# A PSUM accumulator taken from the shared pool, a seventh probabilities tile, block-wise transposes and a new order of jobs in an eight-core attention, FFN and RWKV kernel

### What is the reference?

```python
x = L0_attn_a_x                                   # (4, 1024, 128), float32
x = x + attn_a(layernorm(x), ...)                 # causal attention
x = x + ffn(layernorm(x), W1, b1, W2, b2)
x = x + attn_b(layernorm(x), ...)                 # RWKV mixing, a scan over time
x = x + ffn(layernorm(x), W1, b1, W2, b2)

# attn_a: 16 heads, content part of 8 and rope part of 32 in each head
kv_c = x @ W_kv
kv_c = kv_c * rsqrt(mean(kv_c * kv_c) + EPS) * g_kv
q_c = x @ W_q
q = concat([heads(q_c @ W_qdec), rope(heads(q_c @ W_qrope))])
k = concat([heads(kv_c @ W_kdec), rope(heads(x @ W_krope))])
attn = softmax(where(causal, q @ k.T * scale, -inf))
out = (attn @ heads(kv_c @ W_vdec)) @ W_o

# ffn: weights rounded to their ternary values
h = gelu(x @ ternary(W1).T + b1)                  # 128 -> 512
out = h @ ternary(W2).T + b2                      # 512 -> 128

# attn_b
xm = x * time_mix + shifted(x) * (1 - time_mix)
k, v, r = exp(min(xm @ Wk.T, 60)), xm @ Wv.T, xm @ Wr.T
out = (sigmoid(r) * (scan(k * v) / scan(k))) @ Wo.T
```

### What does the change do?

- The `acc` bank goes and the shared pool has eight banks. The `values` jobs of one stage take a bank of the pool: the first one takes it, ScalarE's copy to `oT` frees it.
- The ring of probability tiles has seven tiles in place of six.
- The transposes of a layer norm's result (`turn`) wait block by block, each for its own block of `xn`, where all waited for the last block.
- The product that puts the FFN's second bias into its bank is a job of its own, `ffn_bias`, which the table can place; `ffn_out` adds to that bank.
- The table of jobs is replaced as a whole, with another order and other banks.

```diff
--- before.py
+++ after.py
@@ -39,7 +39,7 @@
 FF = 4 * C
 NF = FF // P
 K_CLAMP, K_EPS = 60.0, 1e-16
-NBANK, P_RING = 7, 6
+NBANK, P_RING = 8, 7
 NUNIT, MOVED = 4 * G, 2 * G
 K_MOVED = MOVED + G
 UNIT_ORDER = [0, 1, 2, 3, MOVED, 4, 5, MOVED + 1, 6, MOVED + 2, 7, MOVED + 3, *range(K_MOVED, NUNIT)]
@@ -60,6 +60,8 @@
 PIECES = [(s, h, i, k) for s, (c, g) in enumerate(STAGES) for h in range(HG)
           for i in range(QB * c, QB * (c + 1)) for k in range(i // HB + 1)]
 NPIECE = len(PIECES)
+VALUES_END = [FIRST_STEP[s + 1] // 2 for s in range(NSTAGE)]
+VALUES_START = [0] + VALUES_END[:-1]
 PIECE_END = [max(n for n, x in enumerate(PIECES) if x[0] == s) + 1 for s in range(NSTAGE)]
 
 UNITS = [(0, HB), (HB, QB), (HB + QB, QB)]
@@ -86,69 +88,70 @@
 
 NTERMS = 3
 JOB_TABLE = """
...
-join:10 ln:ffn1_0 step:60@3 step:61@0 piece:112@1 piece:113@6 piece:114@2 abs split:10 values:27 ln_apply:ffn1_0 scales acc:8 maximum:10@4 values:28
-values:29 step:62@5 step:63@3 mix_weights step:64@0 step:65@1 step:66@6 step:67@5 step:68@2 piece:115@3 piece:116@0 values:30 abs_sum@1 piece:117@4
...
-gelu:0:1:0 piece:133@4 maximum:11@1 piece:134@3 piece:135@6 piece:136@5 gelu:0:1:1 hidden:0:1:0@2 hidden:0:1:1@0 hidden:0:1:2@4 split:11 piece:137@3
...
-step:156@2 out:14@1 step:157@4 step:158@0 step:159@5 scan:1 values:75 acc:15 values:76 values:77 values:78 values:79 gelu_table ratio:1 out:15@6
...
-ffn_add:2:1 ffn_out:2:1@3 ln:rwkv_2 ln_apply:rwkv_2 clamp:2 turn:rwkv_2@2 rk:2@4 store:1 store:2 rv:2@0 turned:rwkv_2 exp_k:2 tanh:2 rr:2@5
-hidden:1:2:0@6 hidden:1:2:1@1 rwkv_out:2@3 hidden:1:2:2@2 hidden:1:2:3@4 gelu_table:2 gelu:1:2:0 gelu:1:2:1 gelu:1:2:2 gelu:1:2:3 turned:ffn2_2
-ffn_out:1:2@0 gelu:2:2:0 kv_mul:2 turn:ffn2_2@5 scan:2 hidden:2:2:0@6 hidden:2:2:1@1 hidden:2:2:2@3 ratio:2 rwkv_add:2 ln:ffn2_2 ln_apply:ffn2_2
-ffn_add:1:2 ffn_add:2:2 gelu:2:2:1 hidden:2:2:3@2 gelu:2:2:2 gelu:2:2:3 ffn_out:2:2@4
...
+step:60@6 step:61@4 step:62@1 split:10 acc:8 abs_sum@3 piece:115@2 piece:116@0 values:29 values:30@6 piece:117@4 step:63@7 step:64@1 turn:ffn1_0@2
...
+join:12 hidden:0:1:0@2 gelu:0:1:0 gelu:0:1:1 piece:144@4 piece:145@7 hidden:0:1:1@5 piece:146@1 acc:9 hidden:0:1:2@3 out:8@2 split:11 maximum:11@4
...
+values:79 scan:1 out:14@3 out:15@2 heads:3@7 project:3@0 ffn_bias:2:1@1 ffn_bias:1:2@5 ratio:1 ffn_bias:2:2@4 rwkv_add:1 turn:ffn2_1@6 turn:ffn1_2@3
+turned:ffn2_1 turned:ffn1_2 hidden:2:1:0@2 gelu_table hidden:2:1:1@7 hidden:2:1:2@0 hidden:2:1:3@6 ln:ffn2_1 ln_apply:ffn2_1 gelu:2:1:0 ffn_out:2:1
+normalise:13 normalise:14 hidden:1:2:0@3 hidden:1:2:1@2 normalise:15 gelu:2:1:1 gelu:2:1:2 project_add:3 hidden:1:2:2@7 hidden:1:2:3@0 ln:ffn1_2
+gelu:2:1:3 gelu:1:2:0 store:1 gelu:1:2:1 store:2 turned:rwkv_2 turn:rwkv_2@6 ln_apply:ffn1_2 ffn_add:2:1 rk:2@1 ln:rwkv_2 ln_apply:rwkv_2 rr:2@3
+exp_k:2 rv:2@2 clamp:2 tanh:2 gelu:1:2:2 gelu:1:2:3 kv_mul:2 scan:2 ratio:2 turned:ffn2_2 rwkv_out:2@6 rwkv_add:2 ln:ffn2_2 ln_apply:ffn2_2
+ffn_out:1:2 gelu:2:2:0 gelu_table:2 ffn_add:1:2 gelu:2:2:1 gelu:2:2:2 turn:ffn2_2@1 hidden:2:2:0@2 ffn_add:2:2 hidden:2:2:1@3 hidden:2:2:2@7
+hidden:2:2:3@0 gelu:2:2:3 ffn_out:2:2
 """
 
 
@@ -157,7 +160,8 @@
 
 
 
-    order, where, had = [], {}, [0] * NBANK
+
+    order, where, had, given = [], {}, [0] * NBANK, [0] * NBANK
     for text in JOB_TABLE.split():
         text, _, bank = text.partition("@")
         kind, *at = text.split(":")
@@ -165,21 +169,24 @@
         order.append(job)
         if bank:
             had[int(bank)] += 1
-            where[job] = (int(bank), had[int(bank)])
+            given[int(bank)] += kind != "values"
+            where[job] = (int(bank), had[int(bank)], given[int(bank)])
     return order, where
 
 
 READ_BY = dict(
     raw="rotate", restack="stacked", turn="turned", qT="qT_copy", kv="kv_mean", kvT="kvT_copy", content="content_low",
     v="v_copy", maximum="split", out="normalise", heads="heads_copy", project="project_add", abs_sum="scales", hidden="gelu",
-    ffn_out="ffn_add", rk="clamp", rv="kv_mul", rr="tanh", rwkv_out="rwkv_add")
+    ffn_bias="ffn_add", rk="clamp", rv="kv_mul", rr="tanh", rwkv_out="rwkv_add")
 
 
 ORDER, WHERE = make_order()
 LN = {job[1]: n for n, job in enumerate(j for j in ORDER if j[0] == "ln")}
 LN_NAMES = list(LN)
+XN_BEFORE, UNIT_BLOCKS = {}, (4, 2, 2)
+for name in LN_NAMES:
+    XN_BEFORE[name] = sum(4 if done.startswith("pro") else UNIT_BLOCKS[int(done[-1])] for done in XN_BEFORE)
 FFNS = [job[1:] for job in ORDER if job[0] == "ffn_out"]
-VALUES_END = [FIRST_STEP[s + 1] // 2 for s in range(NSTAGE)]
 
 
 def ln_rows(name):
@@ -287,7 +294,6 @@
         def bank(name):
             return ctx.enter_context(nc.psum_tensor(name, [P, H], F32))
 
-        acc = bank("acc")
         shared = [bank(f"shared{i}") for i in range(NBANK)]
 
         x_in = [sem(f"x{k}_in") for k in range(2)]
@@ -302,7 +308,7 @@
         pool_set = sem("pool_set")
         full_ = [sem(f"full{i}") for i in range(NBANK)]
         read_ = [sem(f"read{i}") for i in range(NBANK)]
-        ln_step = sem("ln_step")
+        ln_step, xn_ready = sem("ln_step"), sem("xn_ready")
         rstd_ready = sem("rstd_ready")
         kv_step, kv_power = sem("kv_step"), sem("kv_power")
         cont_rounded = sem("cont_rounded")
@@ -311,7 +317,7 @@
         half_turned, rope_turned = sem("half_turned"), sem("rope_turned")
         max_joined, max_rounded = sem("max_joined"), sem("max_rounded")
         pv_done = sem("pv_done")
-        acc_out, rsum_ready = sem("acc_out"), sem("rsum_ready")
+        rsum_ready = sem("rsum_ready")
         col_step, mix_ready, abs_ready = sem("col_step"), sem("mix_ready"), sem("abs_ready")
         scale_step, tern_step = sem("scale_step"), sem("tern_step")
         edge_moved, exp_done = sem("edge_moved"), sem("exp_done")
@@ -321,12 +327,12 @@
         stored = sem("stored")
 
         def full(eng, *use):
-            b, n = WHERE[use]
+            b, _, n = WHERE[use]
             eng.wait_ge(full_[b], n)
             return shared[b]
 
         def read(eng, *use):
-            b, n = WHERE[use]
+            b, n, _ = WHERE[use]
             eng.wait_ge(read_[b], n)
 
         def freed(ins, *use):
@@ -378,7 +384,7 @@
                 for c in range(start // QB, (start + n) // QB):
                     read(eng, "project", c)
             elif kind.startswith("rwkv"):
-                read(eng, "ffn_out", int(u), 1)
+                read(eng, "ffn_bias", int(u), 1)
             else:
                 read(eng, "rwkv_out", int(u))
 
@@ -400,10 +406,10 @@
                 ins.then_inc(full_[WHERE[use][0]], 1)
 
             def turn(name):
-                pe.wait_ge(ln_step, 4 * LN[name] + 4)
                 ps = take("turn", name)
                 n = ln_rows(name).stop - ln_rows(name).start
                 for i in range(n):
+                    pe.wait_ge(xn_ready, XN_BEFORE[name] + i + 1)
                     ins = nc.tensor.transpose(ps[:, i * P:(i + 1) * P], xn[:, i, :], ident)
                 give(ins, "turn", name)
 
@@ -519,8 +525,7 @@
                 s, j, _ = STEPS[2 * n]
                 c, g = STAGES[s]
                 lo = max(j - QB * c, 0) * P
-                if j == 0 and s > 0:
-                    pe.wait_ge(acc_out, s)
+                acc = take("values", n) if j == 0 else shared[WHERE["values", VALUES_START[s]][0]]
                 if n == 0:
                     read(pe, "v", 0)
                 if j == HB and c == NCHUNK // 2 and s % G == 0:
@@ -536,7 +541,7 @@
                 ins.then_inc(pv_done, 1)
 
             def turn_out(s):
-                pe.wait_ge(acc_out, s + 1)
+                read(pe, "values", VALUES_START[s])
                 ps = take("out", s)
                 for i in range(QB):
                     ins = nc.tensor.transpose(ps[:, i * P:(i + 1) * P], oT[:, i * P:(i + 1) * P], ident)
@@ -571,18 +576,23 @@
                 src = xf[FFNS.index((u, w)) % 2][:, 0:W]
                 give(nc.tensor.matmul(ps[:, 0:W], w1[:, f * P:(f + 1) * P], src, start=True, stop=True), "hidden", u, w, f)
 
-            def ffn_out(u, w):
-
-                ps = take("ffn_out", u, w)
+            def ffn_bias(u, w):
+
+                ps = take("ffn_bias", u, w)
                 blocks = [slice(i * P, (i + 1) * P) for i in range(UNITS[u][1])]
                 nc.tensor.matmul(ps[:, 0:widths[u]].rearrange("p (i c) -> p i c", c=P), ones[0:1, :],
                                  b2_row.unsqueeze(1).broadcast_to([1, len(blocks), P]), start=True, stop=False)
+
+            def ffn_out(u, w):
+
+                ps = shared[WHERE["ffn_bias", u, w][0]]
+                blocks = [slice(i * P, (i + 1) * P) for i in range(UNITS[u][1])]
                 for f in range(NF):
                     read(pe, "hidden", u, w, f)
                     for cols in blocks:
                         ins = nc.tensor.matmul(ps[:, cols], hid[:, f, cols], w2[:, f * P:(f + 1) * P],
```

(60 more changed lines are left out.)

44 lines of the change are left out of this document (35 added, 9 removed).

### What does the profiler show before the change?

How to read it: one execution, slowest core, us unless ns; L and a number is a source line. 1 busy time by engine, 2 the same in 40 slices (tenths; PEclk the granted TensorE clock), 3 DMA queues, 4 the chain that set the end, 5 groups by cost and what they waited for, 6 DMA issues and landing times. The chain is left out here.

```text
span 294.8 us, 5045 instructions; the slowest of 8 cores (286.8 to 294.8 us)
## 1 busy us (share of the span) xinstructions
PE 256.2 (87%) x1652; PEld 163.0 (55%) x1652; DVE 194.8 (66%) x589; ACT 161.0 (55%) x323; POOL 106.2 (36%) x124
## 2 busy tenths in 40 slices
PE   0798998769799799999999699999999999495696
PEld 0423644335455456667766277766667765273574
DVE  2245699799878878888888337867896771302730
ACT  2154989665436346656656355546877576322412
POOL 3196589994232860642169600000000030000300
PEclk9996999988999799999999699999999999657759
DMA  7440358389570284789100000000000000000001
GB/s 217 128 66 10 62 82 118 62 128 130 70 108 18 85 117 48 111 111 126 53 3 0 1 0 3 1 3 1 2 0 3 1 4 0 2 0 0 0 0 38
DMA packets 6633, 14.11 MB, mean 48 GB/s; under 512 B 1706, under 2 KB 2602, under 8 KB 6602
## 3 DMA queue, kind: packets, MB, share of 16 engines
q0 software_dynamic: 3344, 8.43, 20.6%
q1 hardware_dynamic: 2688, 4.40, 6.8%
q10 hardware_dynamic: 576, 0.97, 1.1%
HBM read 3.95 MB, written 0.26 MB: 14 GB/s over the span
## 5 line engine op out<-in xcount | busy, mean ns | idle before, releaser
L736 ACT ACTIVATE probs<-shared 128x512 f32<-128x512 f32 (+1 forms) x160 | 79.9, 561 | 51.4 <-PE shared L513 19.8
L912 DVE CUSTOM_DVE_ANT_0 shared<-shared,future_strip 128x128 f32<-128x128 f32 (+3 forms) x128 | 61.1, 502 | 16.6 <-PE shared L488 16.1
L508 PE MATMUL shared<-q,k 123*128 123x256 f32 x320 | 60.3, 307 | 3.5 <-DMA q<-m_parts 2.7
L488 PE MATMUL shared<-k,q 121*128 121x512 f32 (+2 forms) x192 | 61.6, 400 | 1.5 <-ACT qkvT L680 0.8
L508 PEld LDWEIGHTS shared<-q,k 123*128 123x128 f32 x320 | 47.4, 191 | 14.9 <-issue 6.8
L915 DVE TENSOR_REDUCE mx<-shared 128x1 f32<-128x512 f32 x64 | 44.0, 687 | 9.3 <-PE shared L488 8.7
L1072 POOL TENSOR_TENSOR rstd<-var_eps,half_neg 128x2 f32<-128x2 f32 (+1 forms) x10 | 8.8, 881 | 97.3 <-DVE var_eps L842 97.3
L533 PE MATMUL acc<-probs,v_all 128*32 128x256 f32 (+1 forms) x640 | 42.5, 370 | 0.7 <-ACT probs L736 0.7
L488 PEld LDWEIGHTS shared<-k,q 121*128 121x128 f32 x192 | 33.0, 194 | 17.6 <-issue 11.0
L533 PEld LDWEIGHTS acc<-probs,v_all 128*32 128x32 f32 x640 | 15.7, 110 | 18.4 <-issue 10.2
L467 PE MATMUL shared<-rope,pick 128*96 128x512 f32 x64 | 21.2, 462 | 4.4 <-DVE rope L894 1.7
(11 more groups left out here) (141 smaller groups left out, 369.4 us busy)
## 6 DMA issues: line engine op xcount, KB each, us to landing
q<-rope POOLq DMA_DIRECT2D x12, 256.0 KB, 5.6
k<-rope POOLq DMA_DIRECT2D x6, 256.0 KB, 7.5
k<-probs POOLq DMA_DIRECT2D x6, 256.0 KB, 6.2
table<-rope_table SPq DMA_DIRECT2D x2, 512.0 KB, 6.1
q<-cont SPq DMA_DIRECT2D x12, 64.0 KB
k<-cont SPq DMA_DIRECT2D x12, 64.0 KB
q<-cont POOLq DMA_DIRECT2D x12, 64.0 KB, 7.3
k<-cont POOLq DMA_DIRECT2D x12, 64.0 KB, 7.2
```

What stands on the lines that cost most here:

```text
L488: give(nc.tensor.matmul(ps[:, 0:wide], q_stack[i // HB][0:FLAG_ROW + 1, HG * g + h, i % HB * P:(i % HB + 1) * P], k_stack[kh][0:FLAG_ROW + ...
L508: ins = nc.tensor.matmul(ps[:, hh * Q:(hh + 1) * Q], k_stack[j // HB][0:NROW, h, j % HB * P:(j % HB + 1) * P], q_stack[c * Q // H][0:NROW, ...
L736: freed(nc.scalar.activation(dst, src, ACT.Exp, scale=SCALE), "step", n)
L912: ins = nc.vector.tensor_tensor_reduce(ps, ps, future_strip[:, H - width:H], 1.0, NEVER, ALU.add, ALU.max, accum_out=dst)
```

### How long did it take before?

| what | value |
|---|---|
| median of 3 runs | 297.08 us (296.37 to 297.10) |
| profiled execution, its own time | 296.84 us |
| span of its slowest core (core 0) | 294.8 us, mean granted clock of TensorE 0.919 |
| spans of all cores | 286.8 to 294.8 us, clocks 0.952 to 0.919 |
| PE busy | 256.2 us (87%), 1652 matmuls |
| DVE, ACT, POOL busy | 194.8, 161.0, 106.2 us |
| PE busy, 0 to 40 us | 29.27 of 40 us |
| PE busy, 40 to 90 us | 42.71 of 50 us |
| PE busy, 90 to 150 us | 56.68 of 60 us |
| PE busy, 150 to 210 us | 57.27 of 60 us |
| PE busy, 210 to 250 us | 38.98 of 40 us |
| PE busy, 250 to 275 us; 275 to 295 us | 16.93 of 25 us; 14.40 of 20 us |

### What was predicted before the run?

The prediction took the tensor engine as the bound; middle -5.4, tail -1.5 and transposes -1 gave -7.9 us, less 3 for new waits, leaving about 292.2 us, 8 in 10 between 286.5 and 298.5.

### Faster or slower?

The edit saved 4.0% of the run time.

The changed kernel takes 286.94 us in the median (283.94 to 290.38), where the kernel before took 297.09 us beside it: 0.9597 of the time, 95% interval 0.9545 to 0.9649, some 12 us faster by that ratio. The forecast was 292.2 us.

A forecast was written before the change was run, and what follows sets the result against it.

The forecast's parts named there:

- The first 100 us: Start of the kernel: no gain but a share of the transposes' -1 us; in the slower case, waits of about 7 us.
- new waits: Whole kernel: 3 us taken off the gain for waits that a wholly new order brings.
- The tail: Behind the attention: early bias products, moved hidden jobs and a longer chain to the mixed tile net about -1.5 us.
- the early bias products: Tail: bias products between last hidden product and FFN product, 0.69 and 1.22 us; done early, they take 1.7 us off.
- The moved hidden jobs: Tail: four hidden jobs of the other FFN (3.8 us) move into the 2.94 us layer-norm wait before the last mixing unit.
- the value product behind the gate product: Tail: two matmuls of 1.06 us lengthen the chain to the mixed tile by some 1.7 us; the next turn waits less.
- The first hidden job: Middle: its 2.66 us wait for rounded FFN weights goes, and 2.7 us from the clock: 5.4 us together.
- Split waits of the transposes: Block-wise transposes take a few tenths from each of some five exposed turns, front included: -1 us.
- the added bank and the seventh tile: Accumulator's bank in the pool and seventh probability tile: about nothing.
- The risk named for the other side: Some 5 us idle before the last mixed tile halve the last FFN's clock, 3.5 us; early waits 7 us: 300 us; slower 0.20.

### Why the prediction had the sign right and the size wrong

The kernel got faster, as forecast, but by 4.0% and not by 1.6%. The cause of the gain is the new order of jobs. It shortens TensorE's idle time and the time at half clock that goes with it, in two places above all. Counted against the old order on the new buffers, the new order of the first third alone gives 4.8 us and that of the tail alone 6.1 us. The whole new order gives 13.6 us; the 3 us or so that are left for the stages between are inside the intervals of these ratios. The 1.7 us by which the new buffers slow the old order go off that, which leaves the 12 us. The new buffers alone give nothing: with eight banks, seven tiles and split waits, but the old order, the kernel took 1.0056 times (1.0022 to 1.0090) what the kernel before takes.

**The first 100 us: the term that was missing.** The prediction had no gain there beyond a few tenths for transposes, and took 3 us off the whole gain for new waits. This is its largest error. The new order up to the 68th score piece, with the old order behind, took 0.9893 of the time before, 4.8 us less than the old order on the same structure, and reached the last `values` product 6.9 us earlier. The trace of the kernel before shows the spot: at about 97 us on core 0 PE waited 1.27 us for ScalarE's copy of the accumulator and 0.91 us for the DMA of the row maxima, and then each of the eight cores had a stretch at half clock. In 14 us around that spot PE was busy for 11.46 us at clock 0.88 on core 0 (11.37 to 11.57 us on all cores); in the new order it is busy for 13.93 us at clock 1.00 on core 0, and for 13.28 to 13.94 us on all, with clock 0.74 on one core and 0.99 or 1.00 on seven. No single wait of that stretch was over 1.3 us on any core, and the clock fell on all eight. The Trainium skill, "TensorE: Matmul & The Clock Gate", section "A second HAM failure mode: psum-queue depth-cycling", tells of another kernel in which TensorE idles briefly between groups of matmuls, often enough to make the clock go back and forth; the trace agrees. I had looked at the longest single wait and at averages over 50 and 60 us, where 85 and 94% busy read as "bounded by TensorE"; what PE idled in those stretches was open to a better order, and its cost was raised by the clock. The lead does not show whole in the slowest core: in the changed kernel four of the eight cores still wait 1.3 to 2.8 us for the row maxima at about 80 us, three of them with a stretch at half clock, and have done 30 per cent of their matmuls 5 to 13 us later than the other four.

**The tail: the right job, sized by its own length.** The prediction counted the early bias products as 1.7 us of products taken off the path, and the tail as -1.5 us, a figure it did not add up from its parts. Early bias products alone, in the otherwise old order on the new buffers, cut the tail from 42.4 to 37.3 us and the time from 1.0056 to 0.9857 of that before, 5.9 us, or 4.2 us against the kernel before itself. The products are not taken out of the tail, they move within it: of the 5.1 us by which it is shorter, 1.7 us are idle time, 2.9 us half clock, and only 0.6 us busy time counted at full clock. Put ahead of the first transposes, the bias products fill most of a wait of 2.5 us; 0.60 us is left. Timeline of PE on core 0 of the kernel before, with the bias products late:

```profile
256.90 0.69 PE L407 MATMUL shared<-consts,xn 128*128 128x128 f32 x2 [2.52 <-DVE xn L852]
258.06 3.78 PE L572 MATMUL shared<-xf_even,w_sb 128*128 128x256 f32 x8 [0.47 <-ACT xf_even L665]
261.77 1.22 PE L578 MATMUL shared<-w_late,ones 1*128 1x256 f32 x2
262.92 3.57 PE L583 MATMUL shared<-w_sb,hid 128*128 128x128 f32 x16
```

Its first FFN product takes 3.57 us there, at half clock, and 2.25 us on core 0 with early bias products. But in the kernel before this is so on two cores of eight; on the six others that product took 2.05 us. With the bias products late and the transposes' waits undivided in the new order it took 2.05 us on six cores too, and the tail was still 42.6 us for 37.2 us, with the clock lost later in the tail. So the first FFN product is not where most of the clock comes back. In time this last pair differs by 0.7% only, inside the intervals: what early bias products are worth in the new order is seen in the tail and not resolved by the times. In the profiled execution before, the tail was 38.3 us on six cores and 44.4 us on two, and these two were the slowest of all (294.8 and 294.6 us); in the changed kernel it is 36.2 to 37.1 us on seven cores and 40.1 us on one. So the slowest cores gain more than the mean of 2.7 us.

**The moved hidden jobs and the value product behind the gate product** came out as forecast in their effect on waits: 1.04 us ahead of the mixing unit's transposes for 2.94 us, and 5.05 us ahead of the mixed tile, where 5 us were named. In the time they come to nothing: the whole new tail took 0.9852 of the time before, the early bias products alone 0.9857.

**The first hidden job: the largest term, mis-sized.** The prediction expected the 2.66 us wait of the first hidden job for the rounded FFN weights to go, and as much again from the clock, 5.4 us. At equal work the gain there is 2.1 us. The wait only fell to 1.66 us. TensorE does have 17.5 us of work between the absolute sum and that wait where it had 13.3 us, as the table promised. But VectorE's `scales` job, which stands between that sum and GpSimd's rounding of the weights, comes later in VectorE's own order: GpSimd starts 4.3 us behind the sum where it started 1.1 us behind it, and its chain of 14.7 us is as long as before. I had counted jobs on TensorE and had not followed the chain through VectorE. The clock did better: no fall on seven of eight cores, 0.76 over 7 us on the slowest, for 0.62. But there was less to win than I had read: I had sized the fall on core 0, where it lasted 6.8 us, and on the seven other cores of the kernel before it lasted 3.4 us. That this term was 3.3 us too large hid part of what was missing elsewhere, which is luck.

**Split waits of the transposes**, set at -1 us, can't be told from nothing: with only these undone the kernel took 0.9641 (0.9529 to 0.9753) of the time before, the changed one 0.9597 (0.9545 to 0.9649). That the added bank and the seventh tile give nothing by themselves was right.

**The risk named for the other side**, the clock held at half through the last FFN by the 5 us wait, did not come: the last hidden products took 1.99 us and the last FFN product 1.95 us, full speed. It did come one FFN earlier: the FFN product right behind the mixed tile took 3.35 to 3.62 us on all eight cores, where it had taken 2.05 us on six before. The long wait is not its only cause, as with the early bias products alone it took 3.16 to 3.33 us on six.

What stays open: why the structure alone is 0.5% slower in the old order (its tails were 40.6 to 43.6 us, those before 38.3 or 44.4 us, with the same jobs in the same order); and whether the new order needs the new buffers. In the trace of the changed kernel 99 of 514 writes of a bank start when the seven other banks are all held (core 0), so it does use them, but the new order with seven banks or with a ring of six tiles was not run. Of the mean gain at equal work, 14.0 us, 5.7 us are idle time and 3.7 us half clock; the other 4.7 us are neither by the records, but matmuls whose recorded durations are a little shorter, the row-maximum products and those of the rotated heads above all (some 1.1 us each). I have no cause to show for these.

### What carries over to other kernels?

Read TensorE's idle time in stretches of 10 us with the granted clock beside it, not as an average of a stage or as the longest single wait: here 14 us with TensorE busy for 11.46 us cost the gaps and a stretch at half clock behind them. Look at all cores before a mechanism is read from one: core 0 of the kernel before had its first FFN product of the tail at half clock, and six of eight cores did not. A small product that depends on nothing (a bias by a row of ones) is worth most where TensorE would idle, not where its result is used; price it by the idle time and the half clock that it removes, and by the slowest core, not by its own duration. When an order table and buffers change together, run the old order on the new buffers first.
